# Decoder layer on one core: the passage from self-attention to cross-attention and the feed-forward's entry and GpSimd order rearranged

**Trace summary.** One profiled execution on the slowest core, in us unless ns is written; L12 is line 12 of the kernel. 1 busy time (PEld: TensorE's weight loads), 2 busy tenths in 40 slices (PEclk: granted clock), 3 DMA queues, 4 the chain that ended last, 5 costly groups with the idle time before them and its releaser, 6 DMA issues.

```text
span 1000.5 us, 16036 instructions
## 1 busy us (share of the span) xinstructions
PE 959.2 (96%) x4718; PEld 763.6 (76%) x4718; DVE 663.3 (66%) x2158; ACT 568.5 (57%) x1713; POOL 516.4 (52%) x501
## 2 busy tenths in 40 slices
PE   6899999999888999999999999999989999999996
PEld 5776666666567887888888888888877788777885
DVE  3666767667735757574756656575589788877657
ACT  4447776766844547465655556556464645454534
POOL 1025555555524656655465656555344758867513
PEclk9999999999999999999999999999999999999998
DMA  6840000000112224242242324233132333212102
GB/s 229 243 158 22 22 12 22 22 22 22 58 49 84 70 69 137 81 137 80 78 138 65 121 80 138 80 107 104 43 127 85 127 126 116 95 61 108 43 1 84
DMA packets 78836, 86.70 MB, mean 87 GB/s; under 512 B 4640, under 2 KB 55968, under 8 KB 78752
## 3 DMA queue, kind: packets, MB, share of 16 engines
q1 hardware_dynamic: 78592, 85.43, 26.8%
q10 hardware_dynamic: 160, 0.26, 0.1%
HBM read 79.39 MB, written 6.29 MB: 86 GB/s over the span
## 4 chain that ended last, share of the span: by engine, by line
PE 77%; DVE 7%; issue 6%; ACT 3%; POOL 3%; DMA 3%; SPq 0%; POOLq 0%; ACTq 0%; DVEq 0%
PE bank L564 14%; PE bank L566 14%; PE bank L565 14%; PE bank L817 5%; PE bank L876 4%; PE bank L879 4%; PE bank L878 4%; PE bank L702 3%; PE bank L1037 3%; PE bank L1039 3%; PE bank L1038 3%; PE bank L827 2%; PE bank L710 2%; POOL prob L1550 2%; PE bank L736 1%
## 5 line engine op out<-in xcount | busy, mean ns | idle before, releaser
L1550 POOL TENSOR_TENSOR prob<-prob,rinv 128x512 f32<-128x512 f32 x128 | 138.8, 1085 | 294.0 <-DVE rinv L1913 294.0
L1149 ACT ACTIVATE prob<-prob,nmax 128x128 f32<-128x128 f32 x512 | 198.7, 396 | 3.6 <-DVE nmax L1905 3.6
L1905 DVE CUSTOM_DVE_ANT_0 prob<-bank,consts 128x128 f32<-128x128 f32 x512 | 117.5, 285 | 37.4 <-issue 37.4
L564 PE MATMUL bank<-wd_h,aT_h 128*128 128x512 f32 x256 | 101.2, 395 | 6.0 <-DVE aT_l L2039 4.0
L2046 DVE TENSOR_TENSOR xs<-bank,xs 128x512 f32<-128x512 f32 x64 | 44.1, 689 | 92.7 <-PE bank L566 92.7
L566 PE MATMUL bank<-wd_h,aT_l 128*128 128x512 f32 x256 | 99.8, 390 | 0.0
L565 PE MATMUL bank<-wd_l,aT_h 128*128 128x512 f32 x256 | 99.7, 389 | 0.0
L1149 ACT ACTIVATION_READ_ACCUMULATOR prob<-prob,nmax 128x1 f32 x512 | 99.2, 194 | 0.0
L1232 ACT ACTIVATE aT_h<-bank 128x512 fp32r<-128x512 f32 x64 | 38.1, 596 | 92.3 <-PE bank L566 90.5
L2039 DVE TENSOR_TENSOR aT_l<-bank,aT_h 128x512 fp32r<-128x512 f32 x64 | 44.1, 688 | 40.0 <-ACT aT_h L1232 38.9
L817 PE MATMUL bank<-kT,qc 128*128 128x128 f32 x512 | 67.4, 275 | 0.0
(11 more groups left out here) (211 smaller groups left out, 2756.7 us busy)
## 6 DMA issues: line engine op xcount, KB each, us to landing
cw<-fw_dram SPq DMA_DIRECT2D x56, 192.0 KB, 2.9
cm<-fm_dram SPq DMA_DIRECT2D x56, 192.0 KB, 3.1
fw<-fw_dram SPq DMA_DIRECT2D x21, 512.0 KB, 3.9
fm<-fm_dram SPq DMA_DIRECT2D x21, 512.0 KB, 4.8
wd_r<-wd_dram SPq DMA_DIRECT2D x32, 256.0 KB, 4.9
wraw<-wq_dram SPq DMA_DIRECT2D x12, 512.0 KB, 4.5
v_scratch<-v_st SPq DMA_DIRECT2D x16, 256.0 KB, 3.4
v_r<-v_scratch SPq DMA_DIRECT2D x16, 256.0 KB, 3.5
```

The source lines that it names most:

```text
L564: pe.matmul(out, lh, rh, start=first, stop=False)
L1149: a = act.activation(prob[:, i, e, :], prob[:, i, e, :], ACT.Exp, bias=nmax[:, i, e:e + 1], scale=-1.0, accum_out=rsum[:, i, e:e + 1])
L1550: pool.tensor_tensor(prob[:, i], prob[:, i], bcast(rinv[:, i, :], P, True), ALU.mult)\
L1905: m = dve.tensor_tensor_reduce(prob[:, i, e, :], score_bank[:, bass.ts(e, P)], cmask, -scale, 3.4e38, ALU.add, ALU.min, nmax[:, i, e:e + 1])
```

**Starting point.**

| | us |
|---|---|
| median of 3 runs | 1000.09 |
| lowest, highest | 997.54, 1002.71 |
| the profiled execution's own time | 1002.55 |
| its span | 1000.5 |
| TensorE busy, matmuls | 959.2 (96%) |
| VectorE busy | 663.3 (66%) |
| ScalarE busy | 568.5 (57%) |
| GpSimd busy | 516.4 (52%) |

**Computes.**

```python
x = _layernorm(x + _L0_attn_ref(x, L0_attn_w_qkv, L0_attn_w_o), axis=-1)
x = _layernorm(x + _L0_xattn_ref(x, ctx_4096, ctx_4096, Wq, Wk, Wv, Wd), axis=-1)
x = _layernorm(x + _L0_ffn_ref(x, w1, mean_w1, w2, mean_w2, w3, mean_w3), axis=-1)
# _L0_attn_ref: 32 heads of 16, 8 key/value heads, rotary, causal
# _L0_xattn_ref: 32 heads of 128, 8 key/value heads:
Q = (q @ Wq.T).reshape(b, s, HKV, exp, DK)
K = (k @ Wk.T).reshape(b, s, HKV, DK)
V = (v @ Wv.T).reshape(b, s, HKV, DV)
scores = jnp.einsum('bqhed,bkhd->bheqk', Q, K) * scale      # causal, then softmax
attn = jnp.einsum('bheqk,bkhd->bqhed', probs, V)
return attn.reshape(b, s, H * DV) @ Wd.T
# _L0_ffn_ref: width 1792; each weight is base + mean(|w - base|) * sign(w - base)
h = jax.nn.silu(gate) * up
return jnp.einsum('bsi,hi->bsh', h, W2)
```

**Change tried.** In the last iteration of self-attention the rows 0 to 3 are turned in slots 0, 1 (two of them) and 2, not in 2 to 5, and the query tiles are cut in halves of six matmuls, one half in each slot from 3 on; five halves lie inside the iteration, where four did. Behind it the self-attention output's second part stands between the halves of tile 3. The rows 4 to 7 are all turned before the first two cross scores, which came before row 7. Query tile 5 goes to bank 7. ScalarE's, VectorE's and GpSimd's shares follow; the second half of the values is split only in `first_group`, and the query weights are loaded earlier. In on-chip memory, the buffers cw and cm lie ahead of qc, so that the copy of a query tile no longer waits for the last self scores. In the feed-forward the combined block T1 is formed after the low and high parts of all four weight blocks, the first rebuild of part 1 comes later, and in parts 2 on GpSimd's differences for the next part come one block earlier; ScalarE makes its high parts 4 and 5 after the hidden tiles C22 and C21.

```diff
+                cw = sb("cw", [P, 3, COW], F32, r3)
+                cm = sb("cm", [P, 3, COW], F32, r3)
+                sb("gap_qc", [P, 256], F32, r3)
                 qc = sb("qc", [P, NE, NB * P], F32, r3)
                 wd_l = sb("wd_l", [P, NE, DM], F32R, r3)
-                cw = sb("cw", [P, 3, COW], F32, r3)
-                cm = sb("cm", [P, 3, COW], F32, r3)
...
             wq_load(0, 0)
             wq_load(0, 1)
+            wq_load(0, 2)
+            wq_load(0, 3)
...
             v_load(0, 0)
             v_load(0, 1)
-            wq_load(0, 2)
-            wq_load(0, 3)
...
-            def q_tile(g, r):
+            def q_tile(g, r, to=0):
-                pe.wait_ge(q_copied, n)
+                if to == 0:
+                    pe.wait_ge(q_copied, n)
...
-            def early_q_tile(r):
+            def early_q_tile(r, lo, hi):
-                for k in range(KT):
+                for k in range(lo, hi):
...
-                    if g == 7:
+                    if g == 7 and not last:
                         self_out(b, 0)
-                    if last and 2 <= g <= 5:
-                        early_rows(g - 2)
-                    if last and g >= 6:
-                        early_q_tile(g - 6)
+                    if last:
+                        for i in {0: (0,), 1: (1, 2), 2: (3,)}.get(g, ()):
+                            early_rows(i)
+                        if g >= 3:
+                            i = g - 3
+                            early_q_tile(i // 2, 2 * (i % 2), 2 * (i % 2) + 2)
+                        if g == 6:
+                            self_out(b, 0)
...
+            early_q_tile(2, 2, KT)
             self_values(NB - 1, 1)
-            early_q_tile(2)
+            early_q_tile(3, 0, 2)
             self_out(NB - 1, 1)
-            early_q_tile(3)
+            early_q_tile(3, 2, KT)
...
-            cross_scores(0, 0)
-            cross_scores(0, 1)
             pe.wait_ge(oT_l_ready, 2 * NB)
             pe.wait_ge(y_done, NB)
             turn_rows(7, XN_BANK[7], NB, xnT_turned)
+            cross_scores(0, 0)
+            cross_scores(0, 1)
...
             q_tile(0, 4)
-            q_tile(0, 5)
+            q_tile(0, 5, 7)
...
                 if first:
-                    act.wait_ge(scores_ready, A_UNITS)
+                    act.wait_ge(blkT_ready, 4 * NB)
+                    act.wait_ge(wk_l_ready, NG)
...
             w1_round(0)
             w1_round(1)
-            fx_round(T1)
             gate(0, 3)
             whole_round(0, 3)
             w1_round(2)
             w1_round(3)
+            fx_round(T1)
...
                 gate_added(p, 1, 2)
+                gate_direct(p)
+                hidden_round(p, C22, 1, 1, 7)
+                hidden_round(p, C21, 0, 1, 2)
                 if more:
                     block_high(p + 1, 4)
-                gate_direct(p)
-                hidden_round(p, C22, 1, 1, 7)
-                if more:
                     block_high(p + 1, 5)
-                hidden_round(p, C21, 0, 1, 2)
...
-                for j in range(3):
-                    block_low(p, j)
+                block_low(p, 0)
+                block_low(p, 1)
                 if p + 1 < NP:
                     difference(p + 1, 0)
-                block_low(p, 3)
+                block_low(p, 2)
                 if p + 1 < NP:
                     difference(p + 1, 1)
-                block_low(p, 4)
-                block_low(p, 5)
+                for j in (3, 4, 5):
+                    block_low(p, j)
                 difference(p, 2)
...
-            rebuild(1, 0)
             whole_hidden(0, 1)
             whole_rest(0, 1)
+            rebuild(1, 0)
             rebuild(1, 1)
-            fcombine(T1)
...
             w1_rest(0)
             w1_rest(1)
+            fcombine(T1)
             fcombine(T3)
```

More of the change, by code:

```diff
@@ L619, in turn_rows @@
                 mm.then_inc(ready, 1)
-            def q_tile(g, r):
+            def q_tile(g, r, to=0):
                 n, h, e = 8 * g + r, r // 4, r % 4
-                pe.wait_ge(q_copied, n)
+                if to == 0:
+                    pe.wait_ge(q_copied, n)
                 pe.wait_ge(wq_l_ready, 4 * g + e + 1)
                 for k in range(KT):
-                    mm = split_product(bank[0][:, :], wq_h[:, e, k, :], wq_l[:, e, k, :], xnT_h[h][:, k, :],
+                    mm = split_product(bank[to][:, :], wq_h[:, e, k, :], wq_l[:, e, k, :], xnT_h[h][:, k, :],
                                        xnT_l[h][:, k, :], k == 0, k == KT - 1)
@@ L639, in early_rows @@
                 turn_rows(b, XN_BANK[b], b + 1, xnT_turned)
-            def early_q_tile(r):
-                if r == 0:
+            def early_q_tile(r, lo, hi):
+                if r == 0 and lo == 0:
                     pe.wait_ge(xnT_h_ready, 4)
                     pe.wait_ge(xnT_l_ready, 4)
-                if r >= 2:
+                if r >= 2 and lo == 0:
                     pe.wait_ge(q_copied, r - 1)
                 pe.wait_ge(wq_l_ready, r + 1)
-                for k in range(KT):
+                for k in range(lo, hi):
                     mm = split_product(bank[r % 2][:, :], wq_h[:, r, k, :], wq_l[:, r, k, :], xnT_h[0][:, k, :],
                                        xnT_l[0][:, k, :], k == 0, k == KT - 1)
-                mm.then_inc(q_ready, 1)
+                if hi == KT:
+                    mm.then_inc(q_ready, 1)
             def project_kv(b):
@@ L1175, in self_iteration @@
                         heads_round(b - 1, 1)
+                    if last and g == 7:
+                        q_out(0, 1, True, 1)
                     self_turned(b, g)
@@ L1187, in self_iteration @@
                             key_out(b + 1, 1)
[L1188 to L1192, removed]
+                    if last:
+                        for i in {0: (0,), 1: (1, 2), 2: (3,)}.get(g, ()):
+                            xn_round(i)
+                    if last and g == 5:
                         q_out(0, 0, True)
+                    if last and g == 6:
+                        v_round(0, 0)
             for k in range(KT):
@@ L1208, in _ @@
                 self_iteration(b)
-            q_out(0, 1, True, 1)
+            q_out(0, 2, True)
             heads_round(NB - 1, 1)
@@ L1278, in first_group @@
                     q_out(*Q_TILES[b][0], Q_TILES[b][0][0] == 0)
+                    if b == 1:
+                        v_round(0, 1)
                     if b == 3:
@@ L1361, in w2_round @@
                    .then_inc(w2_h_ready, 1)
-            q_out(0, 2, True)
             q_out(0, 3, True, 1)
@@ L1370, in _ @@
             q_out(0, 4, True)
-            q_out(0, 5, True)
+            q_out(0, 5, True, 7)
             first_group()
@@ L1613, in self_iteration @@
                         values_twice(b)
-                    if g == 3 and not first:
+                    if g == (4 if last else 3) and not first:
                         deviation(b - 1, 0)
-                    if last and 1 <= g <= 4:
-                        wq_rest(0, g - 1)
+                    if last and g < 4:
+                        wq_rest(0, g)
                     if g == 3 and not last:
@@ L1974, in self_iteration @@
                         heads_rest(b, 0)
-                    if g == 2 and not first:
+                    if g == (3 if last else 2) and not first:
                         self_residual(b - 1)
@@ L1986, in self_iteration @@
                         layer_norm(b - 1, b - 1, 0)
-                    if last and 1 <= g <= 4:
-                        if g == 1:
+                    if last and g < 4:
+                        if g == 0:
                             dve.wait_ge(q_all_ready, NB)
[L1990 to L1994, removed]
+                        wq_round(0, g, True)
+                    if last:
+                        for i in {0: (0,), 1: (1, 2), 2: (3,)}.get(g, ()):
+                            xn_rest(i)
+                    if last and g == 6:
+                        v_rest(0, 0)
             for k in range(KT):
@@ L2133, in first_group @@
                     inverse_sums(A_UNITS + b + 1, (b + 1) % 4)
+                    if b == 1:
+                        v_rest(0, 1)
                     if b == 2:
```

**Outcome.** Faster: a run takes 1.2% less time than it did.

| | before | after |
|---|---|---|
| median, us | 1000.2 (4 runs) | 988.63 (4 runs) |
| lowest, highest | 997.54, 1002.71 | 988.1, 988.97 |
| span of the profiled execution | 1000.5 | 987.0 |
| TensorE busy | 959.2 (96%) | 955.2 (97%) |

The ratio is 0.9882, 95% interval [0.9863, 0.9902]: 11.6 us or 1.2% faster, with an interval of 9.8 to 13.7 us.

A forecast was written before the change was run, and what follows sets the result against it. TensorE was taken as the bound, its matmuls busy for 959.2 of 1000.5 us. Gains of 4.5 + 0.7 + 1.8 = 7.0 us, taken as 6 for possible new waits, gave 994.0 us, range 989.5 to 999.0.

The forecast's parts named there:

- the feed-forward's, put at 1.8 us: Feed-forward: making hidden tiles ahead of high parts and reordering the entry removes about half of 3.7 us of waits, 1.8 us.
- TensorE is the bound: Whole kernel: TensorE's matmuls are busy for 959.2 of 1000.5 us, so only idle gaps and slow-clock stretches can be won.
- An even filling of the slots: Last self-attention iteration: six matmuls a slot from slot 3 on cover the softmax chain, saving some 4.5 of 6.9 us.
- The reordered steps behind the iteration: Behind the last self-attention iteration: row 7 before the scores and bank 7 remove waits of 1.46 and 0.69 us, 0.7 net.
- 1.4 us come back: First cross turn: its later softmax uses up 1.6 us of slack, so 1.4 of the 2.15 us gained is given back.
- I take 6 instead of 7: Whole kernel: some of the 7.0 us sum may turn into new waits, so the gain is taken as 6 us.
- The strongest way to the other side: Crowded slots 0 to 2 delay softmax, GpSimd's earlier differences delay low parts: 1003 us; slower by over 0.5% had chance 0.06.

**Why the prediction was right in its direction and wrong in its size.**

The change made the kernel 11.6 us faster, 988.63 against 1000.2 us; forecast was 6 us. The cause is that TensorE no longer waits for the slower engines at two places. One is the passage, from the start of the last iteration of self-attention to the first turning of probabilities in cross-attention: it shrank from 48.43 to 42.21 us, 6.2 us. The other is the feed-forward: it shrank from 229.68 us to 225.92 us in the changed kernel's profiled execution, and to 224.72 and 224.41 us in two kernels with the same feed-forward, so by 3.8 to 5.3 us. The step of the prediction that failed most is the feed-forward's, put at 1.8 us.

1. **"TensorE is the bound; only its gaps and slow stretches can be won."** Right. TensorE's products did not change, and what the stages gained is its waits and its slow matmuls.

2. **"An even filling of the slots takes 4.5 of 6.9 us out of the last self-attention iteration."** A slot is one of the iteration's eight steps; between the softmax turns TensorE has free work, the query tiles. The mechanism was right, and the size a little low. The waits for GpSimd's probabilities fell from 5.24 to 1.75 us. The granted clock in the 10 us after the longest of them rose from 0.83 to 1.00: before, eight matmuls followed each other about 0.43 us apart, the 1.2 GHz level, and after, nearly all 0.23 us apart. Three of the eight, in the kernel before:

```profile
281.94 0.63 PE L566 MATMUL bank<-xnT_h,wq_l 128*128 128x512 f32 x1
282.37 0.63 PE L564 MATMUL bank<-xnT_h,wq_h 128*128 128x512 f32 x1
282.80 0.63 PE L565 MATMUL bank<-xnT_l,wq_h 128*128 128x512 f32 x1
```

   Up to query tile 4 the passage is 5.2 us shorter (41.88 against 36.68 us). Putting the first two tiles whole into slots 4 and 6, with the same work inside the iteration, brought waits of 1.05 and 2.01 us back and made the passage 2.65 us longer. So the evenness itself is about half of the 5.2 us. The other half, from rows turned earlier, one more half tile inside the iteration and the clock, was not taken apart.

3. **"The reordered steps behind the iteration give 0.7 us net: 2.15 us of waits go, and 1.4 us come back as the first softmax of cross-attention uses up its slack."** The size was near, by luck, as two errors cancelled. With the cross scores ahead of row 7 and query tile 5 in the old bank again, the passage was 1.0 us longer. All of that comes from the bank. Turning row 7 earlier gave nothing: query tile 4 began 36.68 us into the passage with and without it. What holds that tile is VectorE's low part of row 7, which ended 0.1 us before it in both. And the 1.4 us were not given back: the slack shrank from 1.6 to 0.3 us, but the first cross turn did not wait.

4. **"In the feed-forward about half of 3.7 us of waits goes, 1.8 us."** This is the term that was mis-sized, and it gave no reason for the half. TensorE waited four times for the low part of a hidden tile (the feed-forward's inner activations). With every feed-forward edit put back the four waits stood again, at 1.01, 1.09, 0.81 and 0.81 us, and the stage took 229.76 us, as in the kernel before (229.68 us). With all edits in they were gone, and it took 224.41 and 224.72 us in two traces: the term measured 5.0 to 5.3 us against the kernel before. It is 3.8 us in the changed kernel's own trace, where a transfer that landed late had made another wait, of 1.23 us.

   A part of the miss is the price of a wait. Its row holds only the idle time. Here is one of the four with its neighbours, in the kernel before:

```profile
857.28 0.39 PE L1039 MATMUL bank<-x2T_h,w_l 128*128 128x512 f32 x1
858.76 0.50 PE L564 MATMUL bank<-w_h,hT_h 128*128 128x512 f32 x1 [1.09 <-DVE hT_l L2247]
859.09 0.39 PE L565 MATMUL bank<-w_l,hT_h 128*128 128x512 f32 x1
```

   From the first start to the last it is 1.81 us, where two matmuls in a full stream take 0.46 us. So the wait cost 1.35 us and not 1.09. The same sum over all four gives 4.7 us for rows that say 3.7, an estimate from the starts. The other 0.3 to 0.6 us of the term are not assigned.

   The entry's order was worth 0.9 to 1.2 us: with it alone put back its wait of 0.95 us came back. The loop has two new orders, ScalarE's and GpSimd's. With the entry's old order in both, putting these two back made the stage 4.2 us longer (229.76 against 225.57 us). Putting back ScalarE's alone cost 0.5 to 0.8 us, and GpSimd's alone 1.4 to 1.7 us. They delay one chain in two places, and TensorE waits only for what goes beyond the chain's slack. The kernel before shows both places, in the timelines of GpSimd, VectorE and ScalarE:

```profile
850.44 2.40 POOL L1649 TENSOR_TENSOR fw<-fw,fm 128x1024 f32<-128x1024 f32 x1
850.56 3.36 DVE L2073 TENSOR_TENSOR w_l<-wf,w_h 128x1024 fp32r<-128x1024 f32 x1 [0.46 <-ACT w_h L1360]
...
855.09 0.61 ACT L1412 ACTIVATE w_h<-ws 128x512 fp32r<-128x512 f32 x1
855.61 0.58 ACT L1431 ACTIVATE silu<-bank 128x512 f32<-128x512 f32 x1
...
856.57 0.63 ACT L1412 ACTIVATE w_h<-wf 128x512 fp32r<-128x512 f32 x1
...
857.38 0.60 ACT L1392 ACTIVATE hT_h<-bank 128x512 fp32r<-128x512 f32 x1 [0.18 <-DVE bank L2243]
```

   In the kernel after, at the same place:

```profile
839.77 2.41 POOL L1661 TENSOR_TENSOR fw<-fw,fm 128x1024 f32<-128x1024 f32 x1
...
841.10 2.16 DVE L2086 TENSOR_TENSOR w_l<-wf,w_h 128x1024 fp32r<-128x1024 f32 x1 [0.46 <-ACT w_h L1374]
```

   VectorE's low part, 3.36, 3.13 and 3.39 us in the three parts with a wait before, took 2.16, 2.39 and 1.42 us after, since GpSimd's difference now comes sooner and lies less over it. On ScalarE it is the first of the two high parts (855.09) that counts: it stood ahead of the gate's silu and made it about 0.5 us later (855.61 and not 855.09). The second (856.57) held nothing here, as the hidden tile's high part behind it still waited 0.18 us for VectorE. In the third of these parts the sizes add up: with GpSimd's order alone put back the wait was 0.33 us, and with both put back it was 0.81 us, 0.5 us more.

   The Trainium skill, page "SBUF — State Buffer", section "Who interferes with whom", says that a VectorE instruction with two inputs in on-chip memory contends with a GpSimd instruction that reads there, and that the port they share is an exclusive lock. The rows agree: GpSimd ended at 852.84, and VectorE's instruction, begun beside it at 850.56, ended 1.1 us after that.

5. **"As some of it may turn into new waits I take 6 instead of 7."** No run bears out this 1 us. In none of the six kernels with something put back did a new wait stand in the feed-forward, and the new waits of the passage lie inside the 6.2 us. The one new wait of the changed kernel's trace (1.23 us) came from the landing time of a transfer, and two other kernels with the same feed-forward lack it.

6. **"The strongest way to the other side: the crowded slots 0 to 2 delay the softmax, and GpSimd's earlier differences delay the low parts."** The first happened only in slot 3, where the wait grew from 0.50 to 1.13 us, and this is counted in the 1.75 us. The second did not: TensorE waited for no low part of GpSimd, and VectorE's became shorter.

The terms of the traces add up to 11.2 to 11.5 us of the 11.6 us between the medians if the feed-forward is taken from the two kernels without the late transfer, and to 10.0 us with the changed kernel's own trace. The interval of the measured gain is 9.8 to 13.7 us. What stays open is 3.5 us of the 13.5 us between the two profiled executions (2.9 + 0.6), in stages where TensorE's instructions are the same. Over eight traces the stage before the passage took 259.0 to 263.6 us, and cross-attention 459.6 to 461.1 us. The kernel before spread over 5.2 us in its first four runs and the one after over 0.9 us. Whether the kernel after meets a short start by more than luck was not tested.

**What to carry to other kernels.**

Where a chain over several engines sets the pace of a slot, spread the bound engine's free work evenly over the slots, in pieces small enough: here half tiles instead of whole ones were worth 2.65 us. Price a wait by the starts around it and not by its row alone: four rows of 3.7 us here cost about 4.7 us. Follow its chain back through each engine; a wait of 0.8 to 1.1 us here had two causes, and putting back one of them alone showed at most 0.35 us. Before reading a stage's gain from two traces, measure what the untouched stages differ by.

**What the runs showed of the hardware.**

- The same TensorE wait in the first 40 us lasted 0.49 to 3.33 us in the eight traces. After 2.53 us, in the kernel before, the granted clock of 35 to 40 us was 0.66, and after 0.49 us, in the changed one, it was 1.00. After 2.61 us, in the kernel with GpSimd's order put back, it was 1.00 too. A wait of that size can thus cost its length alone or about 1.6 us on top, an estimate: 16 matmuls began in those 5 us where 24 began at full clock, and eight matmuls take 0.2 us more each at the slow level. The two levels show in the starts of the timelines, matmuls 0.43 us apart at 1.2 GHz and 0.23 us apart at 2.4 GHz. The Trainium skill, page "TensorE: Matmul & The Clock Gate", section "What's actually happening", lays the slow level to a gate that follows how busy the array has been; the traces agree in that, after the kernel's start, the slow stretches stand behind waits of 2.53 to 3.33 us.
- Two VectorE subtractions of 128x512 took 3.08 us when GpSimd's 2.40 us difference began 0.47 us ahead of them, and 1.92 us when it began 1.65 us ahead. So the landing time of one transfer, through two engines, became a TensorE wait of 1.23 us some 35 us later.
- In two pairs of VectorE's low part and GpSimd's difference, the one that began first kept its time and the other was stretched. Where VectorE began 0.09 us ahead, in the changed kernel, its subtraction took 1.22 us and GpSimd's difference 3.39 us; where GpSimd began 0.12 us ahead, in the kernel before, they took 3.36 and 2.40 us:

```profile
809.67 1.22 DVE L2086 TENSOR_TENSOR w_l<-wf,w_h 128x1024 fp32r<-128x1024 f32 x1
809.76 3.39 POOL L1661 TENSOR_TENSOR fw<-fw,fm 128x1024 f32<-128x1024 f32 x1
```
